# Empty edge places get an index beyond the table, and the gathers of both layers carry a bound

## The chip, the cores and the metric

The kernel runs on one core of a Trainium2 chip. The metric is the time of one execution in microseconds, measured on the device; the median of three runs is used. Beside it there is one execution taken with the hardware profiler, whose trace the argument is made from.

## The reference

A graph has 50000 nodes with 64 features. Its edge list has 100000 entries: 25000 drawn edges, the same edges turned round, and one self edge for each node, sorted by the node at which an edge ends (dst). Two layers follow each other, each on the normalised input `h = relu(layernorm(x))`:

```python
# layer 0
h = concat([h[src], h[dst]], -1)
m = softplus(softplus(h @ W0 + b0) @ W1 + b1) @ W2 + b2
x = x + segment_sum(m, src, 50000)
# layer 1
h = relu(layernorm(x))
z = h + segment_sum(h[src], dst, 50000)
z = relu(z @ W1 + b1) @ W2 + b2
x = x + h + relu(batchnorm(z))
```

So each layer needs, for every edge, the row of another node, and sums over the edges of a node.

## The kernel before

The nodes are cut into 49 blocks of 1024 (`BLOCKS`, `NB`). A self edge needs no fetched row, because its row is that of the block itself; the 50000 other edges ("far" edges) are given places. Each block has nine tiles of 128 places (`CT = 9`, `P = 128`), 1152 places for about 1020 far edges, and the edges of a block are laid into the middle of them. A place that holds no edge is empty: it has no node slot (its one-hot row is all zero), so whatever row is fetched for it adds nothing.

The stages run one after the other, with a barrier between them: setup, `survey` (where each edge goes), `prepare` (layer norm of x into the table `h0_table`, and unpacking of the places), `edges0` (first layer), `edges1` (second layer), `verdict`, and `finish` (batch norm and output). In each stage every engine has its own instruction queue, written out as Python loops over the blocks, and waits on counting semaphores; `rounds` lets an engine work at several blocks at once, with a lag for each step.

`prepare` ends with VectorE unpacking all 441 tiles in one go. `far_src` is the row that each place fetches; an empty place has an index of 0 after the clamp. `taken` is 1 where a place holds an edge.

In `edges0` GpSimd issues one indirect DMA for each tile (`indirect_dma_start`, line 843): 128 rows of 256 bytes from `h0_table` into `gathered[slot]`, one row for each partition. Six buffers of three tiles each (`GK = 3` groups of `GT = 3` tiles, two blocks) are refilled in turn. The first gather of a group waits until TensorE has read an earlier block's rows (`turned`) or ScalarE has come far enough (`exp1_done`); in the loop over blocks such a wait (`hold`) is followed by an increment of another semaphore. TensorE turns the gathered rows (`turn_rows`, L1011) and adds the rows of the other end (L1016), then come three layers of the small network, with ScalarE's exponentials and logarithms between them, and a merge into the node sums.

In `edges1` GpSimd issues the same for rows of 320 bytes (64 features and 16 marks) from `h1_neighbours_table` (line 1226), nine tiles into one buffer, four buffers (`RING`). Here the loop is written out in full, and only the first gather of a block waits, for TensorE and VectorE to have read the buffer four blocks earlier (`nodes_summed`, `matched`). VectorE makes the one-hots (L1237) and compares marks (`match`, L1246), TensorE sums the nodes (`sum_nodes`, L1287 and L1293).

Of the kernel before, what the change touches and what calls it, by code (L numbers as in the profile page):

```python
# [17 lines left out]
RING = 4  # L18
# [54 lines left out]
def gnn_program(nc, x, src, dst, w0, b0, w1, b1, w2, b2, g_w1, g_b1, g_w2, g_b2, gamma, beta, out):  # L73
# [36 lines left out]
    with ExitStack() as ctx:  # L110
# [365 lines left out]
        def prepare(h0_cols):  # L476

            K = 3
            with ExitStack() as ph:
                def t(n, shape, k=RING, dt=F32):  # L480
                    return [ph.enter_context(nc.sbuf_tensor(f"prep_{n}_{i}", shape, dt)) for i in range(k)]
# [15 lines left out]
                local_rows = t("local_rows", [128, 4 * P], 1)[0]  # L497
                src_f, base_f, taken = (t(n, [128, TILES_ALL], 1)[0] for n in ("src_f", "base_f", "taken"))
                xin, centred, squared, normed = (t(n, [128, BW]) for n in ("xin", "centred", "squared", "normed"))
# [14 lines left out]
                with nc.Block("prepare") as block:  # L514
# [57 lines left out]
                    def _(dve):  # L572
# [45 lines left out]
                        dve.wait_ge(unpacked, 1)  # L618
                        V.tensor_scalar(far_src[:, :], src_f[:, :], 0.0, float(N - 1), ALU.max, ALU.min)
                        V.scalar_tensor_tensor(src_mark[:, :], src_f[:, :], 1.0, taken[:, :], ALU.add, ALU.mult)  # L620
                        V.scalar_tensor_tensor(dst_mark[:, :], base_f[:, :], 1.0, taken[:, :], ALU.add, ALU.mult)\
                         .then_inc(unpacked, 1)
                        dve.wait_ge(unpacked, 2)
                        V.tensor_scalar(dst_mark[:, :], dst_mark[:, :], -1.0, None, ALU.add)
                        dve.wait_ge(local_turned, 1)
                        V.tensor_copy(local_rows[:, 0:3 * P], banks[7][:, 0:3 * P])
# [88 lines left out]
        def edges0(h0_cols):  # L715

            LAG = 2
            with ExitStack() as ph:
                def t(n, shape, k, dt=F32):
# [21 lines left out]
                                                                "local_loaded"))  # L741
                cols_loaded = s("cols_loaded")
                dst_hot_ready, x_ready = s("dst_hot_ready"), s("x_ready")
# [40 lines left out]
                with nc.Block("edges0") as block:  # L784
# [46 lines left out]
                    def _(pool):  # L831
                        def gather(k):
                            def body(b, q, turn):
# [3 lines left out]
                                for j in range(GT):  # L837
# [3 lines left out]
                                    elif j == 0:  # L841
                                        wait_from(pool, turned, GK * (b - 1) + k + 1, passed_pool)
                                    pool.indirect_dma_start(  # L843
                                        gathered[slot][:, j * D:(j + 1) * D], None, h0_t,
                                        bass.IndirectOffsetOnAxis(ap=gather_i[q][:, n:n + 1], axis=0))\
                                        .then_inc(gather_done[slot], 16)
                            return body
                        rounds(pool, [(0, gather(k)) for k in range(GK)], BLOCKS, 2)

                    @block.vector  # L850
                    def _(dve):
# [120 lines left out]
                        for i in range(NU):  # L972
# [8 lines left out]
                            if is_far(pp):  # L981
                                stages.append((LAG - (i - 2) // NU, second(UNITS[pp][1])))
                        rounds(dve, stages, BLOCKS, 2)

# [199 lines left out]
        def edges1():  # L1184
# [5 lines left out]
            with ExitStack() as ph:  # L1190
                def t(n, shape, k=2, dt=F32):
# [13 lines left out]
                     "hot_ready", "nodes_summed", "z_in_ready", "pre_done",  # L1205
                     "hid_ready", "post_done", "z_ready", "stats_done", "matched", "doubled", "paired"))
                with nc.Block("edges1") as block:
                    @block.sync
# [8 lines left out]
                    @block.gpsimd  # L1217
                    def _(pool):
                        for b in range(BLOCKS):
                            q = b % RING  # L1220
# [3 lines left out]
                            for c in range(CT):  # L1224
                                tile = b * CT + c
                                pool.indirect_dma_start(  # L1226
                                    gathered[q][:, c * MW:(c + 1) * MW], None, h1_t,
                                    bass.IndirectOffsetOnAxis(ap=far_src[:, tile:tile + 1], axis=0))\
                                    .then_inc(gather_done[q], 16)

                    @block.vector
                    def _(dve):
                        V = nc.vector
                        def one_hot(b, q, turn):
                            wait_from(dve, nodes_summed, b - 1)
# [918 lines left out]
```

## Time and profile before

| | us |
|---|---|
| median of three runs | 1774.12 |
| lowest, highest | 1773.2, 1774.54 |
| the profiled execution | 1776.38 |
| its span, first to last instruction | 1774.5 |
| mean granted TensorE clock | 0.908 of full speed |

The span is what the trace covers; the profiled execution took 1.9 us more than that. A timeline row gives the start in us, the duration in us, the engine, the line of the kernel, the operation, what it writes and reads, and in brackets how long its engine had been idle and what ended that. "issue" means that nothing the profile shows was waited for. POOL is GpSimd, DVE VectorE, ACT ScalarE, PE TensorE.

### The profile page before, as it was taken

How to read it: one execution, taken by the hardware profiler on the slowest of the kernel's cores; microseconds unless marked ns; L12 is line 12 of the kernel's file. 1: busy time of each engine (PE TensorE's matmuls, PEld its weight loads, DVE VectorE, ACT ScalarE, POOL GpSimd, SP SyncE). 2: the span in 40 equal slices, each digit the busy share in tenths (PEclk: the TensorE clock that was granted, in tenths of full speed). 3: DMA queues.
4: the chain of work that ended last, by engine and by line, in shares of the span. 5: the costliest groups of instructions: out<-in, count | busy, mean ns of one | idle time of the engine just before them, and what ended most of it. 6: DMA issues, size and time to landing. Idle time of an engine off the chain costs nothing. (4 is left out here: it accounts for less than half of the span.)

```text
span 1774.5 us, 38847 instructions
## 1 busy us (share of the span) xinstructions
PE 1351.2 (76%) x10949; PEld 990.3 (56%) x10949; DVE 1073.8 (61%) x3556; ACT 949.0 (53%) x2310; POOL 993.0 (56%) x1004
## 2 busy tenths in 40 slices
PE   0066649999999999999999997466676667776665
PEld 0055536777777777777777775344444444444344
DVE  4899965666666676666666766344444444444344
ACT  0099967777777777777777776012222221211244
POOL 1288846545545445455454451777777777777400
PEclk9999999999999999999999999678888887887855
DMA  1267744555455555554555544333333332322179
GB/s 37 55 151 169 163 108 127 127 133 146 120 145 136 130 145 125 134 145 121 145 135 130 146 121 92 81 62 63 63 62 62 62 62 60 62 58 62 21 263 317
DMA packets 435970, 201.68 MB, mean 114 GB/s; under 512 B 382585, under 2 KB 408710, under 8 KB 435866
## 3 DMA queue, kind: packets, MB, share of 16 engines
q1 hardware_dynamic: 343384, 142.00, 31.2%
q0 software_dynamic: 28224, 32.57, 9.7%
q10 hardware_dynamic: 64258, 25.65, 5.3%
q8 instruction: 73, 1.20, 0.3%
q14 instruction: 31, 0.25, 0.0%
HBM read 131.49 MB, written 55.79 MB: 106 GB/s over the span
## 5 line engine op out<-in xcount | busy, mean ns | idle before, releaser
L843 POOL DMA_INDIRECT fast_gathered<-h_table,fast_gather_i x441 | 419.8, 952 | 416.0 <-PE bank L1011 220.3
L1226 POOL DMA_INDIRECT fast_gathered<-h_neighbours_table,far_src x441 | 420.6, 954 | 167.9 <-issue 134.1
L1131 ACT ACTIVATE fast_h<-bank,b_s 128x384 f32<-128x384 f32 (+1 forms) x490 | 299.2, 621 | 150.4 <-PE bank L1038 113.1
L1287 PE MATMUL node_sums<-twice,fast_self_rows 128*64 128x128 f32 x784 | 122.4, 384 | 198.7 <-DMA fast_gathered<-h_neighbours_table,far_src 198.7
L1138 ACT ACTIVATE fast_h<-fast_h 128x384 f32<-128x384 f32 (+1 forms) x490 | 263.8, 558 | 0.0
L1047 PE MATMUL bank<-fast_h,w_s 128*128 128x384 f32 (+1 forms) x490 | 235.3, 562 | 28.0 <-ACT fast_h L1138 28.0
L1318 ACT ACTIVATE fast_z_in<-node_sums 128x512 f32<-128x512 f32 x49 | 29.3, 597 | 420.4 <-PE node_sums L1293 420.4
L1287 PEld LDWEIGHTS node_sums<-twice,fast_self_rows 128*64 128x64 f32 x784 | 105.0, 198 | 236.8 <-issue 231.0
L1293 PE MATMUL node_sums<-fast_hot,fast_gathered 128*64 128x256 f32 (+1 forms) x980 | 212.4, 440 | 0.0
L1272 DVE BATCH_NORM_STATS2 z_stats<-z_t (+1 forms) x48 | 33.3, 694 | 290.8 <-ACT z_t L1329 290.8
L1293 PEld LDWEIGHTS node_sums<-fast_hot,fast_gathered 128*64 128x64 f32 x980 | 139.4, 182 | 61.2 <-issue 36.4
L877 DVE TENSOR_TENSOR fast_message<-bank,b_s 128x192 f32<-128x192 f32 x147 | 52.6, 358 | 195.1 <-PE bank L1067 195.1
L1016 PE MATMUL bank<-fast_dst_hot,fast_own_rows 128*64 128x128 f32 x1568 | 160.7, 278 | 1.0 <-issue 1.0
L1011 PE MATMUL bank<-ident,fast_gathered 128*64 128x128 f32 x882 | 152.3, 282 | 0.0
L1067 PEld LDWEIGHTS bank<-w_s,fast_h 128*128 128x128 f32 x882 | 121.5, 191 | 49.5 <-ACT fast_h L1138 12.1
L1237 DVE TENSOR_SCALAR fast_hot<-iota_row,from_sub 128x256 f32<-128x256 f32 (+1 forms) x441 | 129.2, 366 | 16.9 <-PE node_sums L1293 12.3
L1016 PEld LDWEIGHTS bank<-fast_dst_hot,fast_own_rows 128*64 128x64 f32 x1568 | 125.3, 137 | 11.2 <-issue 2.7
L1047 PEld LDWEIGHTS bank<-fast_h,w_s 128*128 128x128 f32 x490 | 77.4, 189 | 83.2 <-ACT fast_h L1138 72.3
L1067 PE MATMUL bank<-w_s,fast_h 128*128 128x64 f32 x882 | 114.4, 266 | 0.5 <-ACT fast_h L1138 0.5
L908 DVE TENSOR_SCALAR fast_dst_hot<-fast_local,node_col 128x384 f32<-128x384 f32 x294 | 109.0, 412 | 7.4 <-DMA fast_local<-local_rows 7.4
L1011 PEld LDWEIGHTS bank<-ident,fast_gathered 128*64 128x64 f32 x882 | 96.8, 137 | 26.7 <-issue 26.7
L637 PE MATMUL bank<-prep_spread,prep_row_hot 128*128 128x27 f16 x833 | 60.1, 220 | 66.6 <-POOL prep_spread L558 51.2
(242 smaller groups left out, 2948.7 us busy)
## 6 DMA issues: line engine op xcount, KB each, us to landing
fast_local<-local_rows SPq DMA_DIRECT2D x49, 576.0 KB
h_neighbours_table<-fast_h_rows SPq DMA_DIRECT2D x49, 320.0 KB, 6.1
fast_self_rows<-h_neighbours_table SPq DMA_DIRECT2D x49, 320.0 KB, 3.1
h_table<-prep_normed ACTq DMA_DIRECT2D x49, 256.0 KB, 2.8
fast_own_rows<-h_table SPq DMA_DIRECT2D x49, 256.0 KB
fast_own_cols<-h_cols SPq DMA_DIRECT2D x49, 256.0 KB
x_plus_h<-fast_total SPq DMA_DIRECT2D x49, 256.0 KB, 6.6
finish_resid<-x_plus_h SPq DMA_DIRECT2D x49, 256.0 KB, 4.5
```

Of the source, the lines that this page charges most:

```text
L843: pool.indirect_dma_start(gathered[slot][:, j * D:(j + 1) * D], None, h0_t, bass.IndirectOffsetOnAxis(ap=gather_i[q][:, n:n + 1], axis=0))\
L908: last = V.tensor_scalar(dst_hot[q][:, (2 * n + w) * FW:(2 * n + w + 1) * FW], local[q][:, n * FW:(n + 1) * FW], node_col[:, w:w + 1], Non ...
L1011: last = M(to, gathered[q * GK + k][:, j * D:(j + 1) * D], ident[:, :], start=True, stop=True)
L1016: last = M(to, own_rows[q][:, sub * D:(sub + 1) * D], dst_hot[q][:, at:at + P], start=(sub == lo), stop=(sub == hi - 1))
L1047: M(ps_2[:, 0:w], w1_s[:, :], h1[at][:, 0:w], start=True, stop=True).then_inc(pre2_done, 1)
L1067: last = M(ps_raw[:, j * D:(j + 1) * D], h2[at][:, j * P:(j + 1) * P], w2_s[:, :], start=True, stop=True)
L1131: A(to[at][:, 0:w], psum[:, 0:w], ACT.Exp, bias=b_s[:, :]).then_inc(done, 1)
L1138: A(to[at][:, 0:w], to[at][:, 0:w], ACT.Ln, bias=1.0).then_inc(done, 1)
L1226: pool.indirect_dma_start(gathered[q][:, c * MW:(c + 1) * MW], None, h1_t, bass.IndirectOffsetOnAxis(ap=far_src[:, tile:tile + 1], axis=0))\
L1237: last = V.tensor_scalar(hot[q % 2][:, c * HW:c * HW + (hi - lo) * P], iota_row[:, (lo - c + 1) * P:(hi - c + 1) * P], from_sub[:, bass.ds ...
L1287: nc.tensor.matmul(banks[6 + q % 2][h * D:(h + 1) * D, k * P:(k + 1) * P], self_rows[q][:, at:at + D], twice[:, :], start=(k == 0), stop=F ...
L1293: last = nc.tensor.matmul(banks[6 + q % 2][h * D:(h + 1) * D, (a - h * HALF) * P:(z - h * HALF) * P], gathered[q][:, c * MW:c * MW + D], h ...
```

## The change

The index of an empty place becomes 50000, one beyond the last row: `taken` is turned into `empty` (50000 where there is no edge, 0 where there is one), and the larger of it and the clamped index is stored. All 882 gathers get the bound 49999 with the setting that an index beyond it is no error and its row is passed over. Since nothing is then written for an empty place, the buffers of both layers are set to zero once by VectorE, ahead of its loop, and GpSimd waits for that ahead of its first gather.

```diff
--- before.py
+++ after.py
@@ -495,7 +495,8 @@
                 tile_base = t("tile_base", [128, TILES_ALL], 1)[0]
                 tile_sub = t("tile_sub", [128, TILES_ALL], 1)[0]
                 local_rows = t("local_rows", [128, 4 * P], 1)[0]
-                src_f, base_f, taken = (t(n, [128, TILES_ALL], 1)[0] for n in ("src_f", "base_f", "taken"))
+                src_f, base_f, taken, within, empty = (t(n, [128, TILES_ALL], 1)[0] for n in (
+                    "src_f", "base_f", "taken", "within", "empty"))
                 xin, centred, squared, normed = (t(n, [128, BW]) for n in ("xin", "centred", "squared", "normed"))
                 mean, var, log_var, rstd = (t(n, [128, SUBS]) for n in ("mean", "var", "log_var", "rstd"))
                 raw_loaded, x_loaded, stored = ([s(f"{n}_{i}") for i in range(RING)]
@@ -616,12 +617,14 @@
                         V.tensor_scalar(taken[:, :], f[:, :, 2], 0.5, None, ALU.is_gt)
                         V.tensor_tensor(base_f[:, :], tile_base[:, :], f[:, :, 2], ALU.add).then_inc(unpacked, 1)
                         dve.wait_ge(unpacked, 1)
-                        V.tensor_scalar(far_src[:, :], src_f[:, :], 0.0, float(N - 1), ALU.max, ALU.min)
+                        V.tensor_scalar(within[:, :], src_f[:, :], 0.0, float(N - 1), ALU.max, ALU.min)
+                        V.tensor_scalar(empty[:, :], taken[:, :], -float(N), float(N), ALU.mult, ALU.add)
                         V.scalar_tensor_tensor(src_mark[:, :], src_f[:, :], 1.0, taken[:, :], ALU.add, ALU.mult)
                         V.scalar_tensor_tensor(dst_mark[:, :], base_f[:, :], 1.0, taken[:, :], ALU.add, ALU.mult)\
                          .then_inc(unpacked, 1)
                         dve.wait_ge(unpacked, 2)
                         V.tensor_scalar(dst_mark[:, :], dst_mark[:, :], -1.0, None, ALU.add)
+                        V.tensor_tensor(far_src[:, :], within[:, :], empty[:, :], ALU.max)
                         dve.wait_ge(local_turned, 1)
                         V.tensor_copy(local_rows[:, 0:3 * P], banks[7][:, 0:3 * P])
                         V.tensor_copy(local_rows[0:chunks[3][1], 3 * P:4 * P], banks[7][0:chunks[3][1], 3 * P:4 * P])\
@@ -739,7 +742,7 @@
                 rows_loaded, x_loaded, h1_stored, x1_stored, local_loaded = (
                     [s(f"{n}_{i}") for i in range(2)] for n in ("rows_loaded", "x_loaded", "h1_stored", "x1_stored",
                                                                 "local_loaded"))
-                cols_loaded = s("cols_loaded")
+                cols_loaded, gathered_clear = s("cols_loaded"), s("gathered_clear")
                 dst_hot_ready, x_ready = s("dst_hot_ready"), s("x_ready")
                 gather_done = [s(f"gather_done_{i}") for i in range(2 * GK)]
                 (idx_ready, turned, in_ready, pre1_done, exp1_done, h1_ready, pre2_done, exp2_done,
@@ -842,9 +845,11 @@
                                         wait_from(pool, turned, GK * (b - 1) + k + 1, passed_pool)
                                     pool.indirect_dma_start(
                                         gathered[slot][:, j * D:(j + 1) * D], None, h0_t,
-                                        bass.IndirectOffsetOnAxis(ap=gather_i[q][:, n:n + 1], axis=0))\
+                                        bass.IndirectOffsetOnAxis(ap=gather_i[q][:, n:n + 1], axis=0),
+                                        bounds_check=N - 1, oob_is_err=False)\
                                         .then_inc(gather_done[slot], 16)
                             return body
+                        pool.wait_ge(gathered_clear, 2 * GK)
                         rounds(pool, [(0, gather(k)) for k in range(GK)], BLOCKS, 2)
 
                     @block.vector
@@ -980,6 +985,8 @@
                             stages += behind[i]
                             if is_far(pp):
                                 stages.append((LAG - (i - 2) // NU, second(UNITS[pp][1])))
+                        for tile in gathered:
+                            V.memset(tile[:, :], 0.0).then_inc(gathered_clear, 1)
                         rounds(dve, stages, BLOCKS, 2)
 
                     @block.tensor
@@ -1204,6 +1211,7 @@
                  z_ready, stats_done, matched, doubled, paired) = (s(n) for n in (
                      "hot_ready", "nodes_summed", "z_in_ready", "pre_done",
                      "hid_ready", "post_done", "z_ready", "stats_done", "matched", "doubled", "paired"))
+                gathered_clear = s("gathered_clear")
                 with nc.Block("edges1") as block:
                     @block.sync
                     def _(sp):
@@ -1216,6 +1224,7 @@
 
                     @block.gpsimd
                     def _(pool):
+                        pool.wait_ge(gathered_clear, RING)
                         for b in range(BLOCKS):
                             q = b % RING
                             if b >= RING:
@@ -1225,12 +1234,16 @@
                                 tile = b * CT + c
                                 pool.indirect_dma_start(
                                     gathered[q][:, c * MW:(c + 1) * MW], None, h1_t,
-                                    bass.IndirectOffsetOnAxis(ap=far_src[:, tile:tile + 1], axis=0))\
+                                    bass.IndirectOffsetOnAxis(ap=far_src[:, tile:tile + 1], axis=0),
+                                    bounds_check=N - 1, oob_is_err=False)\
                                     .then_inc(gather_done[q], 16)
 
                     @block.vector
                     def _(dve):
                         V = nc.vector
+                        for tile in gathered:
+                            V.memset(tile[:, :], 0.0).then_inc(gathered_clear, 1)
+
                         def one_hot(b, q, turn):
                             wait_from(dve, nodes_summed, b - 1)
                             for c, (lo, hi) in enumerate(windows):
```

## Rows read from the trace of the kernel before

**Rows 1.** The page, part 1: busy time of each engine, share of the span, instructions.

```profile
PE 1351.2 (76%) x10949; PEld 990.3 (56%) x10949; DVE 1073.8 (61%) x3556; ACT 949.0 (53%) x2310; POOL 993.0 (56%) x1004
```

**Rows 2.** Stage table: two windows, the two edge layers.

```profile
core 0: us, PE busy (x) PEld busy (x) DVE busy (x) ACT busy (x) POOL busy (x), PEclk, DMA share, GB/s
...
267.00:1098.00 831.00, 801.49 (x7702) 611.30 (x7700) 549.66 (x1649) 633.16 (x1365) 416.65 (x438) 1.00 0.53 132
1112.50:1668.00 555.50, 370.31 (x1914) 242.36 (x1914) 255.23 (x1453) 107.61 (x190) 420.64 (x441) 0.79 0.30 62
```

**Rows 3.** Groups of instructions: count, busy, mean ns of one, idle before and its releasers.

```profile
L1226 POOL DMA_INDIRECT fast_gathered<-h_neighbours_table,far_src x441 | 420.6, 954 | 167.9 <-issue 134.1 <-POOLq L123 33.8
L843 POOL DMA_INDIRECT fast_gathered<-h_table,fast_gather_i x441 | 419.8, 952 | 416.0 <-PE bank L1011 220.3 <-issue 112.4 <-ACT fast_h L1131 63.4
...
L1011 PE MATMUL bank<-ident,fast_gathered 128*64 128x128 f32 x882 | 152.3, 282 | 0.0
...
L1287 PE MATMUL node_sums<-twice,fast_self_rows 128*64 128x128 f32 x784 | 122.4, 384 | 198.7 <-DMA fast_gathered<-h_neighbours_table,far_src 198.7
```

**Rows 4.** Source view of line 1226: durations min/median/max, and idle before.

```profile
L1226 POOL DMA_INDIRECT fast_gathered<-h_neighbours_table,far_src x441: 940/944/1092, 1112.6 to 1666.4; - x147
...
  issue: 134.1, 440
```

**Rows 5.** Timeline of GpSimd, second layer, first and ninth gather.

```profile
1112.57 0.94 POOL L1226 DMA_INDIRECT fast_gathered<-h_neighbours_table,far_src  x1 [33.77 <-POOLq L123]
...
1122.62 0.94 POOL L1226 DMA_INDIRECT fast_gathered<-h_neighbours_table,far_src  x1 [0.30 <-issue]
```

**Rows 6.** Timeline of GpSimd, first layer, four of one block's gathers.

```profile
699.64 0.94 POOL L843 DMA_INDIRECT fast_gathered<-h_table,fast_gather_i  x1 [4.60 <-PE bank L1011]
...
703.60 0.94 POOL L843 DMA_INDIRECT fast_gathered<-h_table,fast_gather_i  x1 [0.52 <-issue]
...
708.45 0.94 POOL L843 DMA_INDIRECT fast_gathered<-h_table,fast_gather_i  x1 [1.41 <-ACT fast_h L1131]
...
716.61 0.94 POOL L843 DMA_INDIRECT fast_gathered<-h_table,fast_gather_i  x1 [4.59 <-PE bank L1011]
```

**Rows 7.** The page, part 3: packets, MB and share of GpSimd's DMA queue.

```profile
q0 software_dynamic: 28224, 32.57, 9.7%
```

**Rows 8.** Timeline of VectorE, end of the preparation.

```profile
255.45 0.39 DVE L619 TENSOR_SCALAR far_src<-prep_src_f 128x441 int32<-128x441 f32 x1
255.76 0.61 DVE L620 SCALAR_TENSOR_TENSOR src_mark<-prep_src_f,prep_taken 128x441 f32<-128x441 f32 x1
256.29 0.61 DVE L621 SCALAR_TENSOR_TENSOR dst_mark<-prep_base_f,prep_taken 128x441 f32<-128x441 f32 x1
...
257.24 0.55 DVE L626 COPY prep_local_rows<-node_sums 128x384 f32<-128x384 f32 x1
```

**Rows 9.** Timeline of VectorE, two memsets of earlier stages.

```profile
0.89 0.17 DVE L220 MEMSET gw_s<- 128x128 f32 x1 [0.89 <-PEq L2143]
...
18.55 0.72 DVE L349 MEMSET survey_none<- 125x800 f32 x1 [0.50 <-PEq L183]
```

**Rows 10.** Timeline of all engines, start of the first layer.

```profile
262.90 1.16 POOL L843 DMA_INDIRECT fast_gathered<-h_table,fast_gather_i  x1 [19.94 <-DVE fast_gather_i L857]
...
265.62 0.94 POOL L843 DMA_INDIRECT fast_gathered<-h_table,fast_gather_i  x1 [0.30 <-issue]
...
269.74 1.41 DVE L908 TENSOR_SCALAR fast_dst_hot<-fast_local,node_col 128x384 f32<-128x384 f32 x4 [7.37 <-DMA fast_local<-local_rows]
...
271.29 0.48 PE L1011 MATMUL bank<-ident,fast_gathered 128*64 128x128 f32 x1
...
274.51 0.94 POOL L843 DMA_INDIRECT fast_gathered<-h_table,fast_gather_i  x1 [0.30 <-issue]
```

**Rows 11.** Timeline of VectorE, start of the second layer.

```profile
1111.94 5.37 DVE L1237 TENSOR_SCALAR fast_hot<-iota_row,from_sub 128x128 f32<-128x128 f32 x18 [4.54 <-PEq L123]
...
1125.60 0.31 DVE L1246 SCALAR_TENSOR_TENSOR fast_equal<-fast_gathered,dst_mark 128x144 f32<-128x144 f32 x1 [6.59 <-DMA fast_gathered<-h_neighbours_table,far_src]
```

## The prediction

> **What bounds the kernel now.** I read the views in this order. The page's first part gives the busy shares over the span of 1774.5 us [rows 1]: no engine is busy throughout, so the kernel is a row of stages. The stage table [rows 2] shows which engine fills each. In the first edge layer (267 to 1098 us) TensorE is busy 801 of 831 us, GpSimd only 417. In the second (1112.5 to 1668 us) TensorE falls to 370 of 555.5 us, VectorE has 255, ScalarE 108, and GpSimd has 421 plus what lies between its instructions. The list of groups gives the two gathers and who waits at them [rows 3], and the source view of the second one [rows 4] closes the gap: 441 gathers of 940 to 1092 ns, 420.6 us in all, and 134.1 us of idle in 440 pieces that no other engine ends. 420.6 + 134.1 = 554.7 us is the whole stage. From the first start (1112.6) to the last (1666.4) is 553.8 us over 440 steps, 1.2586 us each. The timeline of that queue [rows 5] shows the pattern: 0.94 us of gather, 0.30 us of pause, without a wait for any engine. TensorE waits 198.7 us there for gathered rows [rows 3]. So in the second layer every nanosecond on one gather counts 441 times, and what the other engines or the DMA engines save counts nothing: the DMA share is 0.30 [rows 2].
>
> In the first layer the same gather is covered [rows 3]: GpSimd waits 220.3 us for TensorE and 63.4 us for ScalarE, and TensorE has no idle at all ahead of the matmuls that read the gathered rows (0.0 at L1011). One block takes 16.97 us (699.64 to 716.61 in [rows 6]); its nine gathers take about 9 x 1.25 = 11.25 us, and the rest is waiting (4.59 + 1.41). A gather could grow by about 0.6 us before this layer noticed.
>
> **How many places are empty.** A block has 9 x 128 = 1152 places, 49 blocks have 56448. The 25000 drawn edges, in both directions, are 50000 edges that need a place. So 6448 places are empty, 11.4%, 132 in each block. Places are centred in the block, so about 66 are the first half of tile 0 and 66 the last half of tile 8: 98 gathers are half empty, 343 nearly full. Today each empty place reads row 0 of the table. The queue moves 32.57 MB in 28224 packets [rows 7]; 441 x 128 x (256 + 320) bytes is 32.51 MB, so nothing is passed over now.
>
> **The change, part by part.**
>
> *Index arithmetic at the end of the preparation.* Two VectorE instructions are added, one 128x441 tensor_scalar and one 128x441 tensor_tensor. In [rows 8] such a tensor_scalar (far_src, L619) holds VectorE from 255.45 to 255.76, 0.31 us, and an instruction with two tensors of that size (L620) from there to 256.29, 0.53 us; its full duration is 0.61. I take 0.3 + 0.6 = 0.9 us. They stand ahead of the copy of local_rows at 257.24, whose store starts the stage's last transfer, and VectorE had no idle there: on the path, +0.9.
>
> *Zeroing in the first layer.* Six memsets of 128x192 ahead of VectorE's loop. One of 128x128 lasts 0.17 us, one of 125x800 0.72 [rows 9], so a column costs 0.55/672 = 0.00082 us: 0.17 + 64 x 0.00082 = 0.22 us, six are 1.3 us. GpSimd's first gather waits for VectorE's index copy already [rows 10], so it and all behind it in its queue start 1.3 us later. The third gather ends at 266.56 and its rows land by about 268.6 (2.0 us lie between the ninth gather's end in the second layer, 1123.56, and its reader at 1125.60 [rows 5, 11]). TensorE's first use of gathered rows is at 271.29 [rows 10], held by the one-hots that VectorE makes from 269.74 on, which wait for a DMA. So 1.3 us fit into 2.7 us of slack: 0, and 1.3 if that cover is gone.
>
> *Zeroing in the second layer.* Four memsets of 128x720: 0.17 + 592 x 0.00082 = 0.66 us, together 2.6 us. VectorE is free at 1111.94 [rows 11], so the last ends at 1114.54. GpSimd's wait holds the whole queue of 441 gathers; without it the first starts at 1112.57 [rows 5], 0.63 us after VectorE's first instruction. With the wait it starts 2.0 us later if the release is immediate and 2.6 us later if the same lag comes again; I take 2.3. VectorE's own one-hots start 2.6 us late (5.37 us of them), but TensorE needs them only when the ninth gather has landed, some 13 us after they start. On the path: +2.3.
>
> *The bound on the gathers.* 441 in the first layer are covered, as shown. The 441 in the second are not, and no row shows a gather with a bound. The lower end: if a gather's duration is proportional to the rows it fetches and a passed-over row costs nothing, 11.4% of 420.6 us goes, -48 us. The upper end: the only place where the trace shows something more between two gathers is the head of a group in the first layer's loop, where a wait and a semaphore increment stand: the pause is 0.52 instead of 0.30 us [rows 5, 6]. 0.22 us x 441 = +97 us, if the bound needs as much work in each instruction. Which is nearer? The rows say that a gather's time does not follow what it moves: 256 bytes a row in the first layer and 320 in the second last 952 and 954 ns on average [rows 3]. I take the unchanged gather, 0.
>
> A rule bears on this. By the Trainium skill (DMA: Bandwidth & Descriptors, section "Anatomy of one DMA — SWDGE (gpsimd) path") generation of descriptors is a small, variable part, and many can be emitted before the increment shows. By that rule the saving would be 0 and the sum +3.2 us; by proportion it would be -44.8 us. The equal durations at two row sizes agree with it but do not prove it, since the number of rows is 128 in all of them.
>
> *The end.* Fewer rows land with the last gather, so the 2.0 us of landing above may lose a part, a quarter at most as I see it; I take 0.
>
> **Sum.** 0.9 + 0 + 2.3 + 0 = +3.2 us. The profiled execution took 1776.38 us (span 1774.5 and 1.9 around it), so 1779.6 for it; it lies 2.3 us above the median of the runs, 1774.12, so the median becomes 1777.3. With both ends of the small terms (0.9 + 2.0 - 0.5 to 0.9 + 2.6 + 1.3) this case runs from 1776.5 to 1778.9. A difference of 0.2%, 3.5 us, is about what a measurement of this kernel can tell from no change, and 3.2 lies just inside it.
>
> **Rivals.**
>
> *Half-empty gathers get shorter (faster).* Mechanism: GpSimd writes fewer descriptors in tiles 0 and 8. For it: the stage is all GpSimd time, and 98 gathers lose half their rows. Against it: a gather's time looks like a fixed cost. Full price -48 + 3.2: 1729. At half of that, 1753. It shows as faster once these 98 gathers lose 0.07 us each (6.7/98). TensorE, 370 us of work in 555, would not take over as the bound.
>
> *Every gather of the second layer gets longer (slower).* Mechanism, on one place: GpSimd does something more for each gather, either an instruction ahead of it on its queue or the comparison of 128 indices inside it, and there it is serial, as the pause of 0.30 us shows. For it: the pause grows by 0.22 us where there is more to do, even if the awaited engine had long been done [rows 6]. Against it: the heads of groups in the unrolled start, which carry a wait only, keep 0.30 (the tenth gather, at 274.51 [rows 10]). Half the bound, 0.11 us, gives 48 + 3.2: 1825; the full one 1874. It decides from about 1 ns a gather, since the start-up alone is near the limit; 8 ns alone are 3.5 us.
>
> *The rows are not really passed over* (they are fetched anyway, or replaced by other transfers of the same number). Then the time is that of the forecast, 1777, and only the queue's bytes tell.
>
> **How the numbers follow.** Unchanged gathers, passed over or not: 0.38. Longer: 0.36. Shorter: 0.26. The likeliest gives 1777.3, its own range is 1776 to 1779. For 8 in 10, I cut the strongest third of the shorter case (beyond -32 us, which leaves 1774.1 - 32 + 3 = 1745) and the longer case beyond 0.13 us a gather (57 + 3.2: 1834.5): 1745 to 1835. Faster takes nearly all of the shorter case: 0.24. Within 0.2%: two thirds of the forecast's case and a rest of the shorter one, 0.27. Slower: the longer case and a third of the forecast's own, 0.49.
>
> **What would show it.** In the profile after: the gather of the second layer with its minimum and median apart (shorter case: a minimum far below 940 ns, in two of nine gathers), both raised (longer case), or both at 940 and 944; the pause, 0.30 or more; the first gather of that layer about 2.3 us later after the stage's start, with six and four new memsets of 0.2 and 0.65 us on VectorE; the software queue's bytes at 32.57 x 0.886 = 28.9 MB if rows are passed over. The first layer should keep about 17 us a block. The forecast is wrong if the step from gather to gather leaves 1.2586 us by more than some 15 ns.

## The result and the profile after

The changed kernel takes 1803.13 us (median of four runs, 1802.36 to 1804.73) beside 1774.33 us for the kernel before: a ratio of 1.0163, 95% interval [1.0148, 1.0178]. It is slower by 1.6%, some 29 us. The forecast was 1777.3; the range of 1745 to 1835 holds the time, but through a rival, "every gather of the second layer gets longer", and not through the likeliest case. The profiled execution took 1802.36 us with a span of 1798.2, so 4.2 us lie outside the span, where it was 1.9.

First the page of the kernel after: busy time of each engine, and GpSimd's DMA queue.

```profile
PE 1358.3 (76%) x10949; PEld 999.1 (56%) x10949; DVE 1075.0 (60%) x3568; ACT 948.9 (53%) x2310; POOL 1052.4 (59%) x1004
...
q0 software_dynamic: 28224, 28.91, 8.6%
```

GpSimd has grown by 59 us, TensorE by 7 (its weight loads by 9) and VectorE by 1 [rows 1], and GpSimd's queue moves 28.91 MB instead of 32.57 [rows 7]: the empty places are passed over, as the change says. The stage table of the kernel after shows where this counts, in the columns of [rows 2]:

```profile
267.00:1098.00 831.00, 800.75 (x7701) 610.97 (x7698) 549.44 (x1648) 632.49 (x1364) 455.96 (x440) 1.00 0.53 130
1112.50:1690.00 577.50, 377.62 (x1912) 251.47 (x1913) 253.36 (x1450) 105.92 (x187) 439.96 (x439) 0.78 0.27 56
```

In the first layer GpSimd has 39 us more work, TensorE is as busy as before, and the layer behind it begins only 0.9 us later (VectorE's first instruction there, below). The second is 22 us longer. GpSimd's work grows by 19 us there, TensorE's by 7 at nearly the same granted clock, and VectorE and ScalarE have 2 us less. The groups of the kernel after and the source view of its second-layer gather (durations min/median/max) give the size:

```profile
L846 POOL DMA_INDIRECT fast_gathered<-h_table,fast_gather_i x441 | 457.5, 1037 | 380.4 <-PE bank L1018 213.9 <-issue 110.0 <-ACT fast_h L1138 32.9
L1235 POOL DMA_INDIRECT fast_gathered<-h_neighbours_table,far_src x441 | 442.3, 1003 | 169.9 <-issue 131.3 <-DVE fast_gathered L1245 35.9 <-PE node_sums L1306 2.7
```

```profile
L1235 POOLq MOVE  x441: 29/29/29, 1115.8 to 1676.0; - x147
L1235 POOL DMA_INDIRECT fast_gathered<-h_neighbours_table,far_src x441: 992/997/1146, 1116.6 to 1692.0; - x147
```

The gather went from 940/944 to 992/997 ns [rows 4], the minimum with the median, so no gather is shorter, although a block's empty places all lie in its outer tiles (in the last, shorter block, behind its edges). From the first start to the last it is 1691.96 - 1116.62 = 575.34 us over 440 steps, 1.3076 us each where it was 1.2586 [rows 4]: 0.049 x 440 = +21.6 us. (The median grew by 53 ns; the mean of all gathers, 1003 where it was 954, by 49, as the step did.) There is also one instruction more for each gather, a register MOVE of 29 ns on GpSimd's queue (POOLq). The timeline of GpSimd in the kernel after has the first and the ninth gather of that layer; the pause between two is 0.30, as in [rows 5]:

```profile
1116.62 0.99 POOL L1235 DMA_INDIRECT fast_gathered<-h_neighbours_table,far_src  x1 [35.89 <-DVE fast_gathered L1245]
...
1127.11 0.99 POOL L1235 DMA_INDIRECT fast_gathered<-h_neighbours_table,far_src  x1 [0.30 <-issue]
```

The small terms stand in VectorE's timeline of the kernel after: the end of the preparation, the zeroing of the first layer, the zeroing of the second.

```profile
255.61 0.38 DVE L621 TENSOR_SCALAR prep_empty<-prep_taken 128x441 f32<-128x441 f32 x1
...
257.38 0.61 DVE L627 TENSOR_TENSOR far_src<-prep_within,prep_empty 128x441 int32<-128x441 f32 x1
257.91 0.55 DVE L629 COPY prep_local_rows<-node_sums 128x384 f32<-128x384 f32 x1
...
262.85 1.26 DVE L989 MEMSET fast_gathered<- 128x192 f32 x6 [4.20 <-PEq L123]
...
1112.88 2.93 DVE L1245 MEMSET fast_gathered<- 128x720 f32 x4 [4.70 <-PEq L123]
1115.73 4.80 DVE L1250 TENSOR_SCALAR fast_hot<-iota_row,from_sub 128x128 f32<-128x128 f32 x18
...
1129.39 0.31 DVE L1259 SCALAR_TENSOR_TENSOR fast_equal<-fast_gathered,dst_mark 128x144 f32<-128x144 f32 x1 [6.94 <-DMA fast_gathered<-h_neighbours_table,far_src]
```

The end, first in the kernel before, then in the kernel after: the last gather, the first use of its rows by VectorE and by TensorE, and GpSimd's first instruction of the stage that follows.

```profile
1666.35 0.94 POOL L1226 DMA_INDIRECT fast_gathered<-h_neighbours_table,far_src  x1 [0.30 <-issue]
...
1670.03 0.31 DVE L1246 SCALAR_TENSOR_TENSOR fast_equal<-fast_gathered,dst_mark 128x144 f32<-128x144 f32 x1 [0.76 <-DMA fast_gathered<-h_neighbours_table,far_src]
...
1670.24 2.21 PE L1287 MATMUL node_sums<-twice,fast_self_rows 128*64 128x128 f32 x13 [4.41 <-DMA fast_gathered<-h_neighbours_table,far_src]
...
1689.24 0.10 POOL L1406 MEMSET finish_bn_eps<- 128x1 f32 x1 [21.94 <-POOLq L123]
```

```profile
1691.96 1.00 POOL L1235 DMA_INDIRECT fast_gathered<-h_neighbours_table,far_src  x1 [0.30 <-issue]
...
1694.32 2.17 PE L1300 MATMUL node_sums<-twice,fast_self_rows 128*64 128x128 f32 x13 [3.27 <-DMA fast_gathered<-h_neighbours_table,far_src]
...
1694.40 0.30 DVE L1259 SCALAR_TENSOR_TENSOR fast_equal<-fast_gathered,dst_mark 128x144 f32<-128x144 f32 x1
...
1712.38 0.10 POOL L1419 MEMSET finish_bn_eps<- 128x1 f32 x1 [19.42 <-POOLq L123]
```

From the last gather to that memset it is 22.9 us before and 20.4 after: 2.5 us come back. 1.6 of them are the landing: TensorE starts 1.4 us behind the gather's end (1694.32 - 1692.96) instead of 3.0 (1670.24 - 1667.29). Another 0.8 lies in TensorE's sums of that block, which take 5.6 us instead of 6.4, at a mean granted clock of 0.69 of full speed instead of 0.60; in the kernels below that fetch every row the same sums take 5.4 to 6.4 us, so this part is not shown to come from the change. The balance of the span: the second layer's VectorE starts 0.9 us later (1111.94 to 1112.88); its first gather follows 3.74 us behind that instead of 0.63, +3.1; the 440 steps, +21.6; the drain, -2.5; the final stage (1774.5 - 1689.24 = 85.3 before, 1798.2 - 1712.38 = 85.8 after), +0.6. Together +23.7, the whole difference of the spans. Outside the span lie another 2.3 us.

### The profile page after: what moved, and what is told of

It is laid out like the page before. It is cut to its first block and busy times, and to the rows that moved or that the text cites. A ratio compares the mean times of both kernels' runs of the same rounds, so it can differ in the third digit from the quotient of the medians.

```text
span 1798.2 us, 39742 instructions
## 1 busy us (share of the span) xinstructions
PE 1358.3 (76%) x10949; PEld 999.1 (56%) x10949; DVE 1075.0 (60%) x3568; ACT 948.9 (53%) x2310; POOL 1052.4 (59%) x1004
## 3 DMA queue, kind: packets, MB, share of 16 engines
q0 software_dynamic: 28224, 28.91, 8.6%
## 5 line engine op out<-in xcount | busy, mean ns | idle before, releaser
L846 POOL DMA_INDIRECT fast_gathered<-h_table,fast_gather_i x441 | 457.5, 1037 | 380.4 <-PE bank L1018 213.9
L1235 POOL DMA_INDIRECT fast_gathered<-h_neighbours_table,far_src x441 | 442.3, 1003 | 169.9 <-issue 131.3
L1300 PE MATMUL node_sums<-twice,fast_self_rows 128*64 128x128 f32 x784 | 133.2, 410 | 213.6 <-DMA fast_gathered<-h_neighbours_table,far_src 184.9
L1300 PEld LDWEIGHTS node_sums<-twice,fast_self_rows 128*64 128x64 f32 x784 | 114.8, 212 | 251.7 <-issue 164.7
L1018 PE MATMUL bank<-ident,fast_gathered 128*64 128x128 f32 x882 | 152.5, 282 | 0.0
L1250 DVE TENSOR_SCALAR fast_hot<-iota_row,from_sub 128x256 f32<-128x256 f32 (+1 forms) x441 | 119.7, 344 | 11.8 <-PE node_sums L1306 11.8
L1018 PEld LDWEIGHTS bank<-ident,fast_gathered 128*64 128x64 f32 x882 | 97.0, 137 | 26.7 <-issue 26.7
```

The lines of the kernel that those rows point to most:

```text
L846: pool.indirect_dma_start(gathered[slot][:, j * D:(j + 1) * D], None, h0_t, bass.IndirectOffsetOnAxis(ap=gather_i[q][:, n:n + 1], axis=0), ...
L1018: last = M(to, gathered[q * GK + k][:, j * D:(j + 1) * D], ident[:, :], start=True, stop=True)
L1235: pool.indirect_dma_start(gathered[q][:, c * MW:(c + 1) * MW], None, h1_t, bass.IndirectOffsetOnAxis(ap=far_src[:, tile:tile + 1], axis=0) ...
L1250: last = V.tensor_scalar(hot[q % 2][:, c * HW:c * HW + (hi - lo) * P], iota_row[:, (lo - c + 1) * P:(hi - c + 1) * P], from_sub[:, bass.ds ...
L1300: nc.tensor.matmul(banks[6 + q % 2][h * D:(h + 1) * D, k * P:(k + 1) * P], self_rows[q][:, at:at + D], twice[:, :], start=(k == 0), stop=F ...
```

## The experiments

Four theories of the 53 ns stood at the start: that each gather with a bound pays for the check, whatever its indices (T1); that passing rows over is what costs (T2); that the register move does (T3); and, within T1, whether the check is paid for each index or once for each instruction. A ratio is to the kernel before on the same chip, with its 95% interval. Gather durations are the source view's min/median/max in ns.

**start_only.** The changed kernel without the bound; empty places name the last row of the table and are fetched. What is left is the index arithmetic, the zeroing and the wait.

```diff
-    ..., axis=0), bounds_check=N - 1, oob_is_err=False)      (both layers)
+    ..., axis=0))
-    V.tensor_scalar(empty, taken, -float(N), float(N), ALU.mult, ALU.add)
+    V.tensor_scalar(empty, taken, -float(N - 1), float(N - 1), ALU.mult, ALU.add)
```

> The whole change but the bound: both layers' buffers are zeroed and waited for, the two index instructions are there, and an empty place gets the last row (49999) instead of one beyond. If the bound costs what the gathers grew by, they are back at 944 ns here and what is left is the start: about 4 us over the kernel before (0.9 for the indices and 3.1 for the second layer's memsets, as the changed kernel's trace has them), 1778. If the memsets, the waits or the new row for empty places slowed the gathers, they stay near 997 ns and the time near 1803.

1780.36 us beside 1777.7, ratio 1.0016 [1.0006, 1.0025]: 1.1 to 4.4 us, and 3.2 was the sum for these parts. The source view of its gather has the durations of the kernel before:

```profile
L1234 POOL DMA_INDIRECT fast_gathered<-h_neighbours_table,far_src x441: 940/944/1088, 1117.4 to 1670.7; - x147
```

**bound_in_range.** The bound is back, but no index lies beyond it, so that nothing is passed over.

```diff
-    V.tensor_scalar(empty, taken, -float(N), float(N), ALU.mult, ALU.add)
+    V.tensor_scalar(empty, taken, -float(N - 1), float(N - 1), ALU.mult, ALU.add)
```

> The changed kernel with the bound, but an empty place gets the last row (49999), so no index is ever beyond the bound and nothing is passed over. First theory (the check is paid by every gather, whatever its indices): 997 ns a gather and 1803 us or 1 to 2 more, with 32.57 MB on the software queue. Second theory (passing rows over is what costs): 944 ns in the median and about 1778 us.

1805.02 us, ratio 1.0151 [1.0133, 1.0169], 32.57 MB on the queue. Its gather, by the source view:

```profile
L1235 POOL DMA_INDIRECT fast_gathered<-h_neighbours_table,far_src x441: 995/1000/1107, 1117.0 to 1693.2; - x147
```

The whole loss is there without one passed-over row. T1 holds, T2 falls.

**bound_in_register.** The changed kernel with the bound put into a register once for each layer.

```diff
+    last_row = pool.to_reg(N - 1)
-    ..., bounds_check=N - 1, oob_is_err=False)
+    ..., bounds_check=last_row, oob_is_err=False)
```

> The changed kernel with the bound put into a register once in each layer instead of once for each gather. The trace of the changed kernel has one register move of 29 ns on GpSimd's queue for each gather. If the growth comes from that move (third theory), a gather falls back towards 944 ns and the time to about 1779. If the comparison lies inside the gather (first theory), it stays at 997 ns and the time at about 1801 to 1803; then only the 2.4 us by which the execution outgrew its span could go with the 882 moves.

1799.87 us, ratio 1.0123 [1.0107, 1.0139]. The moves are gone and the gather is as long as with them:

```profile
L1237 POOL DMA_INDIRECT fast_gathered<-h_neighbours_table,far_src x441: 996/1000/1123, 1115.9 to 1691.8; - x147
```

T3 falls for the gather. Outside the span 1.9 to 2.5 us are left, as before, so the 2.3 us went with the 882 moves.

**none_fetched.** Every index of the second layer's gathers lies beyond the table (a column of a constant tile); the neighbour sums are left out, and the quick path is taken.

```diff
-    bass.IndirectOffsetOnAxis(ap=far_src[:, tile:tile + 1], axis=0),
+    bass.IndirectOffsetOnAxis(ap=beyond[:, tile:tile + 1], axis=0),
```

> The changed kernel in which every place of the second layer gets an index beyond the table, so all 128 rows of its 441 gathers are passed over; the second layer's neighbour sums are left out of the result by that, and the final verdict is set to the fast path. If a passed-over row saves nothing (first theory), the gathers are 997 ns again, the step 1.30 us and the time about 1800. If a passed-over row saved its share, 128 of them would shorten a gather by far more than the 66 in a half-empty tile, which shortened it by less than 5 ns: then the gathers would be much below 997. If passing over is what costs (second theory), they would be longer than 997 ns. Rows land sooner either way.

1803.38 us. The source view and the page's queue row:

```profile
L1236 POOL DMA_INDIRECT fast_gathered<-h_neighbours_table,fast_beyond x441: 993/1000/1152, 1117.1 to 1693.4; - x147
```

```profile
q0 software_dynamic: 28224, 13.11, 4.6%
```

A gather that fetches no row takes as long as one that fetches 128. Passing over saves bytes and none of the gather's time, so the forecast's *half-empty gathers get shorter* had nothing to stand on.

**half_rows.** The kernel before, with gathers of partitions 0 to 63 alone in the second layer; the other half of the sums is left out.

```diff
-    gathered[q][:, c * MW:(c + 1) * MW], None, h1_t, ...(ap=far_src[:, tile:tile + 1], ...
+    gathered[q][0:64, c * MW:(c + 1) * MW], None, h1_t, ...(ap=far_src[0:64, tile:tile + 1], ...
```

> The kernel before, with no bound; the second layer's 441 gathers carry the indices of partitions 0 to 63 alone and write 64 rows each (the neighbour sums of the other half are left out, so the output changes; the buffers are zeroed once, and the second layer's quick path is taken whatever the bounds on the nodes say). It asks what the 944 ns of a gather are made of: T1 says that GpSimd works through every index, so that a gather of 64 takes well under 944 ns, 500 to 700, and a comparison of some 0.4 ns for each index is what the bound adds; a rival says that most of the duration is fixed for each instruction and that the bound adds a fixed piece, and then 64 rows take 850 to 944 ns. By T1 the second layer then is bound by something else than the gathers, with 1.25 us between two starts down to about 1.1 or less, and the time is 1650 to 1710 us; by the rival 1760 to 1780.

1760.32 us (one run) beside 1775.19. The source view:

```profile
L1228 POOL DMA_INDIRECT fast_gathered<-h_neighbours_table,far_src x441: 893/903/1039, 1114.7 to 1651.6; - x147
```

Half of the indices take 41 ns off, 0.64 ns for each; if that holds down to none, some 860 ns of a gather are there whatever the number (an estimate from two sizes). The rival's duration came true, so T1's supplement, that an index costs several ns, fell. This alone does not say how the bound is paid.

**half_rows_bound.** half_rows with the bound, in a register.

```diff
-    ...(ap=far_src[0:64, tile:tile + 1], axis=0))
+    ...(ap=far_src[0:64, tile:tile + 1], axis=0), bounds_check=last_row, oob_is_err=False)
```

> half_rows (gathers of 64 rows in the second layer, 903 ns each in its trace) with the bound on those gathers, held in a register; no index lies beyond the table, and half of the neighbour sums are left out as there. Theory A, that the bound is a comparison for each index, gives half of the 53 to 56 ns that 128 indices cost: gathers of 928 to 933 ns and 1.232 us from start to start, a span some 12 us above that of half_rows (1758). Theory B, that the bound is a fixed piece of each instruction, gives 955 to 960 ns, 1.26 us and a span some 24 us above.

```profile
L1229 POOL DMA_INDIRECT fast_gathered<-h_neighbours_table,far_src x441: 932/938/1087, 1115.0 to 1665.3; - x147
```

1772.84 us (one run). The bound adds 35 ns to a gather of 64 and 56 to one of 128 (944 to 1000 in bound_in_register). Two unknowns from two sizes: (56 - 35)/64 = 0.33 ns for each index and 14 ns for each instruction. The steps from start to start say nearly the same: they grew by 30 ns at 64 indices (1.2203 to 1.2506 us) and by 50 at 128 (1.2586 to 1.3088), which gives 0.31 and 10 ns. The span grew by 12.2 us (1758.1 to 1770.3, two chips), Theory A's figure; its 928 to 933 ns were missed by 5 and its step of 1.232 us by 19 ns, as it left out that the step of half_rows was 1.2203 already. Neither theory came true whole: by these two sizes most of the bound at 128 indices is a price for each index, and a small piece is fixed.

**bound_outer_tiles.** bound_in_register with the second layer's bound on tiles 0 and 8 and on the last block alone.

```diff
+    bound = dict(bounds_check=last_row, oob_is_err=False) if c in (0, CT - 1) or b == BLOCKS - 1 else {}
-    ..., axis=0), bounds_check=last_row, oob_is_err=False)
+    ..., axis=0), **bound)
```

> bound_in_register with the bound left only on those gathers of the second layer that can hold an empty place: tiles 0 and 8 of each block and all of the last block, 105 of 441; the first layer keeps its bound. T1, that each bounded gather pays for itself and no other, gives gathers of two kinds, 996 to 1000 ns (105) and 940 to 944 ns (336), and a time some 336 x 0.05 = 17 us below bound_in_register: 1.002 to 1.004 of before. A rival, that one bounded gather puts the queue into a state in which all are longer, leaves 1.011 to 1.014. If passing rows over is worth anything it shows here against start_only (1.0016), which pays the zeroing alone.

1783.34 us, ratio 1.0042 [1.0028, 1.0056], just above what T1 gave (its interval reaches into it) and far from the rival. GpSimd's timeline of that kernel, tiles 7 and 8 of one block, and tiles 0 and 3 of the next (1 and 2, left out, have 1.03 and 0.97):

```profile
1604.45 0.94 POOL L1238 DMA_INDIRECT fast_gathered<-h_neighbours_table,far_src  x1 [0.30 <-issue]
1605.70 1.01 POOL L1238 DMA_INDIRECT fast_gathered<-h_neighbours_table,far_src  x1 [0.30 <-issue]
1607.01 1.01 POOL L1238 DMA_INDIRECT fast_gathered<-h_neighbours_table,far_src  x1 [0.30 <-issue]
...
1610.93 0.94 POOL L1238 DMA_INDIRECT fast_gathered<-h_neighbours_table,far_src  x1 [0.30 <-issue]
```

The step is long where the bound is. Worked out over all blocks from the same timeline, tiles 0 and 8 have a mean of 1.010 and 1.008 us, tiles 3 to 7 0.942 to 0.945, and tiles 1 and 2, behind the bounded ones, 0.978 and 0.966 (0.954 and 0.967 in the kernel before). It is not faster than start_only, so what passing over gains at the end does not show.

**bound_first_layer** and **bound_second_layer.** start_only with the constant bound on one layer each.

```diff
+    ..., bounds_check=N - 1, oob_is_err=False)      (first layer's gather, or second layer's)
```

> The changed kernel with the bound on the first layer's 441 gathers alone, and empty places that name the last row of the table, so that nothing is passed over. The theory that a longer gather costs nothing in the first layer, where no engine waits for it, gives gathers of 991 to 1000 ns there and 940 to 944 in the second layer, and a time of start_only (1.0016 of before) with the half of what the register moves add outside the span, 1.2 us: 1.001 to 1.004 of before. The rival, that the 0.05 us for each gather is paid in the first layer too, where GpSimd's gathers share the tables' stores and loads, gives 1.008 to 1.015 of before.

> The changed kernel with the bound, as a constant, on the second layer's gathers alone, and empty places that name the last row: the counterpart of bound_first_layer, whose 441 register moves put nothing outside the span (2.2 us, as before). T1 gives gathers of 995 to 1000 ns in the second layer and 940 to 950 in the first and, with start_only, a span of about 1777 + 21.6 = 1799. Two theories of the 2.3 us outside the span: that the number of moves decides (882 cost it, 441 don't), which gives 2.0 to 2.5 us between span and time and a ratio of 1.012 to 1.014; or that those of the second layer cost it, 4.1 to 4.5 us and 1.014 to 1.016.

bound_first_layer: 1779.48 us, ratio 1.0026 [1.0014, 1.0037], not told apart from start_only. bound_second_layer: 1800.46 us, 1.0130 [1.0113, 1.0147]. The source views of the bounded gather of the one and of the other:

```profile
L846 POOL DMA_INDIRECT fast_gathered<-h_table,fast_gather_i x441: 991/997/1470, 265.8 to 1079.6; - x147
```

```profile
L1234 POOL DMA_INDIRECT fast_gathered<-h_neighbours_table,far_src x441: 992/997/1146, 1117.0 to 1692.4; - x147
```

The same growth of the median costs nothing that shows in the layer where GpSimd waits for others, and all of its 21.6 us in the other. Each of the two has 441 moves and 1.9 to 2.5 us outside its span, while 882 moves have 4.1 to 4.5 in every run. So neither layer's moves cost it alone, and both together do; what the 2.3 us are stays open.

**fewer_rows** and **fewer_rows_last.** What half_rows offers without a bound: shorter gathers where the placing leaves the end of a tile empty, and no gather for a tile that has no edge. (Both kernels let a gather's indices begin at partition 0, so the empty places at the front of tile 0 are not left out. Their clears, counts and the waits for one gather less are not printed.)

```diff
+    if b == LAST and c == CT - 1:
+        continue
+    rows = 96 if c == CT - 1 else P
-    gathered[q][:, c * MW:(c + 1) * MW], None, h1_t, ...(ap=far_src[:, tile:tile + 1], ...
+    gathered[q][0:rows, c * MW:(c + 1) * MW], None, h1_t, ...(ap=far_src[0:rows, tile:tile + 1], ...
-    V.tensor_copy(counts[:, 4:5], bound_faults)
+    V.scalar_tensor_tensor(counts[:, 4:5], edge_taken[:, 0:1], bound_faults, edge_taken[:, 1:2], ALU.add, ALU.add)
```

> The kernel before, without any bound: the second layer's gathers of each block's last tile carry the indices of partitions 0 to 95 alone, and the last block's first tile, which holds no edge, is not gathered; the counts that choose the quick path also see that those places are empty. From half_rows (64 rows fewer take 41 ns off a gather, 0.64 ns for each) 49 gathers are 0.02 us shorter, 1.0 us, and one step of 1.26 us goes; the last tile's fewer rows may land earlier, as in the changed kernel (up to 1.5 us); two small operations at the end of the preparation and the four clears of a corner cost 0.5 us or less. So 1772 to 1775 beside a before of 1776, a ratio of 0.998 to 0.9995. The rival, that steps shortened at single tiles are waited for elsewhere, gives no change.

fewer_rows left out the last block's first tile, which does hold edges; its counts saw that, the kernel took the general path, and 10712.77 us say nothing on the question. The second has the right tile:

> fewer_rows with the tile that is left out put right: the empty places of the last, shorter block lie behind its edges, so that its last tile holds none and its first holds some (fewer_rows left out the first, its counts saw that, and the kernel took the general path, so that its time says nothing here). The terms are those of fewer_rows: 49 gathers shorter by 0.02 us, 1.0 us, one step of 1.26 us less, up to 1.5 us at the drain, 0.5 us or less paid for: 0.998 to 0.9995 of before. The rival: no change, since shortened steps are waited for elsewhere.

1770.77 us beside 1775.11, ratio 0.9976 [0.9967, 0.9985]: faster than both kernels, by 0.24% of the time before, and just beyond what was expected. In its timeline the last tile's gather stands out with 0.92 us:

```profile
1651.54 0.94 POOL L1234 DMA_INDIRECT fast_gathered<-h_neighbours_table,far_src  x1 [0.30 <-issue]
1652.79 0.92 POOL L1234 DMA_INDIRECT fast_gathered<-h_neighbours_table,far_src  x1 [0.30 <-issue]
...
1662.79 0.94 POOL L1234 DMA_INDIRECT fast_gathered<-h_neighbours_table,far_src  x1 [0.30 <-issue]
```

Over all blocks that tile's gather has a mean of 0.919 us where the kernel before has 0.942: 23 ns for 32 indices, near the 20 expected. From the first start to the last it is 550.1 us instead of 553.8: 1.25 for the step that is gone, 1.4 for the 48 short ones, and 1.0 in all at tiles 0 to 3, where the steps differ between the two executions for no reason that the runs show. From the last gather to the final stage it takes 21.9 us instead of 22.9, which lies in the spread (21.7 to 23.1) of the five kernels that fetch rows with every gather.

## Where the prediction held and where it failed, point by point

By its own sign the forecast is wrong: the step from gather to gather left 1.2586 us by 49 ns, and some 15 was the limit. That 1745 to 1835 holds the time is the merit of the longer case, which had 0.36 beside 0.38 for the forecast's own, and not of the sum. In the kernel after, two small terms that the sum put at nothing or lacked, -2.5 us at the end and +2.3 outside the span, nearly cancel, so that without the longer gathers the profiled execution would have grown by 4.4 us, near the sum's 3.2; that is luck.

- **What bounds the kernel**: right. The 440 steps of the second layer carry 21.6 of the 23.7 us, and bound_first_layer shows the cover of the first.
- **The bound on the gathers**: wrong, and this decided. "I take the unchanged gather, 0" should have been +21.6 us, 49 ns for each of 440 steps. The row it went by, equal durations at 256 and 320 bytes, says that the bytes of a row cost nothing; it says nothing on work done for each index. The step from "does not follow what it moves" to "does not follow the bound" failed. The bounds held: the duration grew by 53 ns, a quarter of the upper end. Of the rival's two places the second, the comparison of 128 indices inside, fits what was measured (about 0.33 ns for each index and 14 ns fixed); its first, the instruction ahead on the queue, exists too but costs no step.
- **The Trainium skill's rule** (DMA: Bandwidth & Descriptors, section "Anatomy of one DMA — SWDGE (gpsimd) path"), that many descriptors can be emitted before the cost of one more shows: the runs agree, as 64 indices fewer save 41 of 944 ns. The saving of 0 for passed-over rows came as by that rule; the sum of +3.2 did not, because the bound has a price of its own.
- **Half-empty gathers get shorter**: fell, by none_fetched. **Rows not really passed over**: fell, by the bytes (28.9 MB had been worked out, 28.91 came).
- **Index arithmetic, +0.9**: the two instructions hold VectorE for 0.30 + 0.53 us; the copy is at 257.91 instead of 257.24 [rows 8]. Right, to 0.2 us.
- **Zeroing, first layer, 0**: 1.26 us of memsets (1.3 had been worked out), no wait of TensorE ahead of L1018. Right.
- **Zeroing, second layer, +2.3**: it is 3.1. Four memsets take 2.93 us instead of 2.6, and GpSimd starts 0.8 us behind the last, so the lag comes again: the end of the range that was not taken (2.6), and 0.5 beyond it. Together with the arithmetic, start_only's +0.16% lies where 3.2 us had been put.
- **The end, 0**: wrong. It gave back 2.5 us, 1.6 of it by the landing, where 0.5 was the most that the prediction allowed. The placing counted "66 at each end" as the mean of all blocks; the last, shorter block has its spare places behind its edges, and its last tile holds none, so nothing is fetched by the last gather. TensorE starts 1.4 us behind that gather's end in the three kernels that pass those rows over (after, bound_in_register, bound_outer_tiles), and 3.0 to 3.3 in the five that fetch them (before, start_only, bound_in_range and the two with the bound in one layer). From the gather to the final stage it is 20.4 us in the three and 21.7 to 23.1 in the five. none_fetched, whose last gather fetches nothing either, lies between, with 1.9 and 21.5 us; why it isn't with the three stays open.
- **Outside the span**: the sum had no term for a change there, and 2.3 us came with the 882 register moves.

## What to carry to other kernels

Where one engine's row of small instructions sets a stage, cost every option of that instruction as if it were paid at each of them: 49 ns a step look like nothing and were 21.6 us, and in the stage where the engine waits anyway nothing of them showed. Work that a DMA skips is not work that its issuer skips: to shorten a gather, give it fewer indices (41 ns for 64), do not mark them as void. A bound that is kept goes into a register once, and only on the gathers that need it.

## What the runs showed of the hardware

- A gather of 128 rows takes 944 ns, of 64 rows 903 (of 96, by means, 919 beside 942), of 128 with none fetched (and a bound) 1000: by these sizes most of it is fixed. The bytes of a row (256 or 320, both 944 in the median) and the rows fetched (0 or 128 under a bound, both 1000) make no difference to it.
- The software queue counts 32 packets a gather whatever it fetches (28224 for 882 gathers in all of these kernels; 28192 where one gather is gone), so packets are no evidence for passing over; bytes are. About 4 bytes a passed-over row remain: 13.11 MB in none_fetched are 50000 x 256 bytes for the first layer, 62896 x 4 for the rows passed over and 0.06 that every kernel has.
- The register moves ran far ahead of the gathers they belong to: the last at 1676.0 us, its gather at 1692.0. With them a step takes 1.3076 us, without them (bound_in_register) 1.3088: 29 ns for each of 441 did not lengthen a step.
